# Soft mixture of experts in one block, with the next batch's logits between a batch's mixing steps

**Profile.** How to read it: one execution, slowest core, us unless ns; L and a number is a source line. 1 busy time by engine, 2 the same in 40 slices (tenths; PEclk the granted TensorE clock), 3 DMA queues, 4 the chain that set the end, 5 groups by cost and what they waited for, 6 DMA issues and landing times. The chain is left out here.

```text
span 3201.8 us, 66135 instructions
## 1 busy us (share of the span) xinstructions
PE 2493.0 (78%) x24678; PEld 1417.3 (44%) x24682; DVE 1611.1 (50%) x2639; ACT 1785.8 (56%) x2718; POOL 750.7 (23%) x1058
## 2 busy tenths in 40 slices
PE   5888888860777859956999999999999763557743
PEld 3555555540655636632333333333333653445522
DVE  4767686777445537746455445545542653200121
ACT  2444444443333235536999999999999221325311
POOL 1202020300000006841121122112111035341343
PEclk9999999985888879977999999999999876778866
DMA  6800000001000014464656756664661443455546
GB/s 201 269 21 1 1 2 1 1 3 31 1 0 0 0 22 133 138 153 96 116 108 124 125 97 125 125 113 95 134 124 19 131 131 116 161 180 190 194 147 229
DMA packets 263831, 308.73 MB, mean 96 GB/s; under 512 B 112640, under 2 KB 192016, under 8 KB 263440
## 3 DMA queue, kind: packets, MB, share of 16 engines
q1 hardware_dynamic: 251280, 271.48, 34.1%
q0 software_dynamic: 12288, 33.57, 3.2%
HBM read 157.37 MB, written 147.59 MB: 95 GB/s over the span
## 5 line engine op out<-in xcount | busy, mean ns | idle before, releaser
L1672 ACT ACTIVATE at_PT<-at_pS 128x1024 f32<-128x1024 f32 (+2 forms) x1152 | 1001.9, 1264 | 7.5 <-PE at_pS L1699 7.5
L1530 POOL TENSOR_SCALAR_AFFINE_SELECT at_PT<-at_PT 128x256 f32<-128x256 f32 (+1 forms) x384 | 195.8, 519 | 820.4 <-ACT at_PT L1672 820.1
L1699 PE MATMUL at_pS<-hd_QT,hd_KT 99*32 99x512 bf16 (+3 forms) x5120 | 315.7, 351 | 6.7 <-DVE at_QT L1644 5.2
L1699 PE MATMUL at_pS<-at_QT,at_KT 99*32 99x512 bf16 (+3 forms) x5120 | 314.3, 349 | 2.9 <-issue 1.3
L2243 PE MATMUL tl_bank<-tl_W,tl_xT 128*128 x896 | 241.9, 410 | 70.3 <-issue 53.2
L1717 PE MATMUL at_pO<-at_PT,at_V 128*32 128x512 f32 (+3 forms) x2560 | 284.8, 529 | 0.3 <-POOL at_PT L1530 0.3
L1717 PE MATMUL at_pO<-at_PT,hd_V 128*32 128x512 f32 (+3 forms) x2560 | 284.2, 528 | 0.0
L1620 DVE COPY at_OT<-at_pO 128x512 f32<-128x512 f32 x64 | 44.3, 692 | 474.1 <-PE at_pO L1717 469.6
L1699 PEld LDWEIGHTS at_pS<-hd_QT,hd_KT 99*32 99x32 bf16 x5120 | 108.9, 95 | 269.5 <-ACT at_PT L1672 179.6
L1699 PEld LDWEIGHTS at_pS<-at_QT,at_KT 99*32 99x32 bf16 x5120 | 109.0, 95 | 264.2 <-ACT at_PT L1672 175.2
L482 ACT ACTIVATE la_ft<-la_ft 128x1024 f32<-128x1024 f32 x128 | 135.3, 1057 | 162.1 <-DVE la_ft L335 161.9
(11 more groups left out here) (331 smaller groups left out, 4224.1 us busy)
## 6 DMA issues: line engine op xcount, KB each, us to landing
tl_xin<-rows_in SPq DMA_DIRECT2D x56, 512.0 KB
rows_out<-tl_yout SPq DMA_DIRECT2D x56, 512.0 KB
score_terms<-at_parts SPq DMA_DIRECT2D x60, 384.0 KB, 4.8
rows_in<-la_zeros SPq DMA_DIRECT2D x8, 2048.0 KB, 7.7
rotated_qk<-qk_qkT SPq DMA_DIRECT2D x16, 1024.0 KB, 4.3
at_qk<-rotated_qk SPq DMA_DIRECT2D x60, 256.0 KB, 4.3
rows_in<-la_zeros SPq DMA_DIRECT2D x4, 3072.0 KB, 11.4
values<-qk_rv SPq DMA_DIRECT2D x64, 192.0 KB, 4.6
```

The costliest lines, as they stand in the source:

```text
L1530: nc.gpsimd.affine_select(out=d, in_=d, compare_op=ALU.is_ge, fill=0.0, base=0, pattern=of, channel_multiplier=-1).then_inc(masked, 1)
L1672: nc.scalar.activation(PT[u % 6][:, 0:banks, 0:width], pS[u % 3][:, 0:banks, 0:width], ACT.Exp, scale=HD ** -0.5).then_inc(exp_done, 1)
L1699: last = mm(pS[u % 3][r:r + 32, b, col:col + 512 - off], KT[par][0:KS, h, kb * P + r:kb * P + r + 32], QT[par][0:KS, h, c * 512 + off:(c + ...
```

**Starting point.**

| | before |
|---|---|
| median of 3 runs | 3209.32 us |
| the profiled execution's own time | 3204.45 us |
| its span in the profile | 3201.8 us |
| mean granted TensorE clock | 0.888 |
| PE busy, share of the span | 2493.0 us, 78% |
| DVE busy | 1611.1 us, 50% |
| ACT busy | 1785.8 us, 56% |
| POOL busy | 750.7 us, 23% |
| first sm product with `mu` / last with `SO` | 798.2 us / 1162.6 us |

**Reference program.**

```python
xn = _layernorm(x, ln_gamma, ln_beta)
x_unit = _l2norm(xn, axis=-1)
mu_unit = _l2norm(mu, axis=0)                     # mu: (256, 16 experts, 16 slots)
logits = jnp.einsum('bnd,des->bnes', x_unit * scale, mu_unit)
dispatch = jax.nn.softmax(logits, axis=1)         # over the 2048 tokens
combine = jax.nn.softmax(logits.reshape(B, N, E * S), axis=-1).reshape(B, N, E, S)
slot_in = jnp.einsum('bnd,bnes->besd', xn, dispatch)
h = gelu(jnp.einsum('besd,edh->besh', slot_in, w1) + b1)
slot_out = jnp.einsum('besh,ehd->besd', h, w2) + b2
out = jnp.einsum('besd,bnes->bnd', slot_out, combine)
```

**Patch.**

- The slots' norm (`mu`), and the loads of `mu`, gamma, beta and scale, move to the load stage at the start of the kernel; there they precede the statistics of the first batch in VectorE's order.
- The stage of the statistics and the three blocks of the soft mixture become one unrolled block.
- The work in logits and mixing is cut into units of two tiles (`PB` = 8 to a batch), ("A", b, i) for logits and ("C", b, i) for mixing, with one copy of both tiles' transposes. In the list of units, batch b+1's A units alternate with batch b's C units; two A units are placed in b's serial stretch.
- Row norms are made in parts of 4 or 8 tiles; normalising for later batches is placed at six points of the serial stretches of batches 0 and 1.
- Logits are scaled by ScalarE instead of VectorE; the running maximum by pairs becomes reductions over four tiles; transposes read `XN` directly, and GpSimd's copy is gone.
- Sixteen Gelu calls with bias become one addition of the bias on VectorE and two Gelu calls. Output products of the experts write 32 partitions each (two experts), and `b2` is added by VectorE, in place of a product with `pick`.

```diff
@@ load_and_constants
+            act.dma_start(mu[:, :, :], io["mu"].rearrange("(c p) n -> p c n", p=P)).then_inc(mu_loaded, 16)
...
+            act.wait_ge(ss_ready, 2)
+            nc.scalar.activation(sq[:, 0, :], ty[:, :], ACT.Sqrt).then_inc(root_ready, 1)
+            act.wait_ge(rows_loaded, 48)
...
+            dve.wait_ge(mu_loaded, 16)
+            v.tensor_tensor(sq[:, :, :], mu[:, :, :], mu[:, :, :], ALU.mult).then_inc(ss_ready, 1)
+            dve.wait_ge(sumd, 1)
...
+            v.tensor_tensor(mu[:, :, :], mu[:, :, :], tz[:, :].unsqueeze(1).broadcast_to([P, DC, NS]), ALU.mult)
             dve.wait_ge(x_loaded, 16)
             with dve.Fori(0, TPB) as i:
                 nc.vector.bn_stats(st[:, ds(i, 1), :], X[:, ds(i, 1), :])
@@ soft_mixture
+    UNITS = [("A", 0, i) for i in range(PB)]
+    AHEAD = 2
+    for b in range(B):
+        if b + 1 < B:
+            UNITS += [("A", b + 1, i) for i in range(AHEAD)]
+        for i in range(PB):
+            if b + 1 < B and AHEAD + i < PB:
+                UNITS.append(("A", b + 1, AHEAD + i))
+            UNITS.append(("C", b, i))
...
+    EARLY = PB + PB // 2
+    for w, (lo, hi) in enumerate(((EARLY, 3 * PB), (3 * PB, 4 * PB))):
+        for g in range(lo, hi):
+            XN_AT.setdefault((w, (g - lo) * 6 // (hi - lo)), []).append(g)
...
-            with dve.Fori(0, NT // 4) as q:
-                ...
-            with dve.Fori(0, B) as b:
-                ...
+            newton_rstd(nc, dve, mean[:, :], rstd[:, :], st[:, :, :], ln, ve_ready, root_ready, 0, 2)
...
+            for p in range(PB // 2):
+                normalise(2 * p)
+                normalise(2 * p + 1)
+                if p:
+                    norm(p - 1)
+            normalise(PB)
+            norm(PB // 2 - 1)
+            maxima(0, 0)
+            for g in range(PB + 1, EARLY):
+                normalise(g)
+            maxima(0, 1)
+            norm(part_of(1, 0))
+            maxima(0, 2)
+            maxima(0, 3)
...
+                minus_maximum(0)
+                minus_maximum(1)
+                between(1)
+                minus_maximum(2)
+                between(2)
+                minus_maximum(3)
+                between(3)
...
+                v.tensor_tensor(Hs[:, :, :], pH[:, :, :], b1[:, :].unsqueeze(2).broadcast_to([P, NP, S0]), ALU.add).then_inc(hs_ready, 1)
+                between(5)
...
+                for i in range(PB):
+                    add(b, i)
+                    for q in range(1, QT):
+                        if b + 1 < B and i == max(2 * q + 2 - AHEAD, q - 1):
+                            maxima(b + 1, q)
@@ ScalarE
+            def unit(n):
+                if n + 1 < NU and UNITS[n + 1] != LAST_C:
+                    turned(n + 1)
+                scale_logits(n)
...
+                for a in range(2):
+                    rows = slice(a * HID, (a + 1) * HID)
+                    last = sc.activation(Hp[rows, :, a * S0:(a + 1) * S0], Hs[rows, :, :], ACT.Gelu)
@@ TensorE
+            def unit(n):
+                if n + 1 < NU and UNITS[n + 1] != LAST_C:
+                    turn(n + 1)
+                product(n)
...
-                for h in range(2):
-                    for k in range(4):
-                        mm(pA[h][:, 0:D], Hp[:, h * 4 + k, :], w2[:, h * 4 + k, :], start=(k == 0), stop=False)
-                    last = mm(pA[h][:, 0:D], pick[:, h * P:(h + 1) * P], b2[:, :], start=False, stop=True)
+                for k in range(NP):
+                    h, j = k // 4, k % 4
+                    last = mm(pA[h][32 * j:32 * j + 32, 0:D], Hp[:, k, :], w2[:, k, :], start=True, stop=True)
...
+                for u in rest(b):
+                    unit(UNITS.index(u))
@@ build
-        stage("n2", finish_rstd, keep, st, NT, 2)
         stage("sm", soft_mixture, io, keep, st)
```

More of the change, by code:

```diff
@@ L676, in soft_mixture @@
[L676 to L685, removed]
-    with ExitStack() as sub:
[L687 to L754, removed]
@@ new lines, in soft_mixture @@
+    b1, b2 = mem.sb("b1", [P, NP]), mem.sb("b2", [P, 2, D])
+    ln = {n: mem.sb(f"ln_{n}", [P, NT]) for n in ("t1", "t2", "ve", "var")}
+    XN = [mem.sb(f"XN{u}", [P, TPB, D + 2]) for u in range(3)]
+    L = [mem.sb(f"L{u}", [P, TPB, NS]) for u in range(2)]
+    ss, root, rn, tmp = (mem.sb(n, [P, NT]) for n in ("ss", "root", "rn", "tmp"))
+    junk = mem.sb("junk", [P, 4, D])
+    xT = [mem.sb(f"xT{u}", [P, DC, 2 * P]) for u in range(3)]
+    cm, mrow, ccol = mem.sb("cm", [P, NS]), mem.sb("mrow", [P, NS]), mem.sb("ccol", [P, 2])
@@ new lines, in soft_mixture @@
+    nrm = [mem.sb(f"nrm{u}", [P, TPB]) for u in range(2)]
+    Ed = [mem.sb(f"Ed{u}", [P, 4, NS]) for u in range(2)]
+    si, siT, rsi = mem.sb("si", [P, 2, D]), mem.sb("siT", [P, DC, NS]), mem.sb("rsi", [P, 2])
+    cmq, dg = Ed[0], siT[:, 0, :].rearrange("p (h q) -> p h q", h=2)
+    Hs, Hp = mem.sb("Hs", [P, NP, S0]), mem.sb("Hp", [P, NP, 2 * S0])
+    SO = mem.sb("SO", [P, 2, D])
+    C = [mem.sb(f"C{u}", [P, 2, NS]) for u in range(3)]
+    rs, rr = mem.sb("rs", [P, NT]), mem.sb("rr", [P, NT])
@@ new lines, in soft_mixture, with part_of @@
+    PARTS = [(b, p, n) for b in range(B) for n in [2 if b == 0 else 4] for p in range(PB // n)]
+    def part_of(b, i):
+        return next(k for k, (pb, p, n) in enumerate(PARTS) if pb == b and i // n == p)
+    EARLY = PB + PB // 2
+    XN_AT = {}
+    for w, (lo, hi) in enumerate(((EARLY, 3 * PB), (3 * PB, 4 * PB))):
+        for g in range(lo, hi):
+            XN_AT.setdefault((w, (g - lo) * 6 // (hi - lo)), []).append(g)
+    PARTS_AT = {(0, 2): [part_of(1, 4)], (0, 5): [part_of(2, 0), part_of(2, 4)], (1, 5): [part_of(3, 0), part_of(3, 4)]}
@@ L813, in soft_mixture, with _ @@
         block = sub.enter_context(nc.Block())
+        LOADED = 16 * (6 + E0)
+        @block.sync
+        def _(sp):
+            for dst, src in ((w1[:, 0, :, :], io["w1"][:, 0:P, :].rearrange("e p h -> p e h")),
+                             (w1[:, 1, :, :], io["w1"][:, P:D, :].rearrange("e p h -> p e h")),
+                             (w2[0:HID, :, :], io["w2"].rearrange("(k a) h d -> a h k d", a=2)[0]),
+                             (w2[HID:P, :, :], io["w2"].rearrange("(k a) h d -> a h k d", a=2)[1]),
+                             (b1[0:HID, :], io["b1"].rearrange("(k a) h -> a h k", a=2)[0]),
+                             (b1[HID:P, :], io["b1"].rearrange("(k a) h -> a h k", a=2)[1])):
+                with nc.allow_non_contiguous_dma(reason="a bias as columns, once"):
+                    sp.dma_start(dst, src).then_inc(loads, 16)
+            for e in range(E0):
+                rows = slice(e % 8 * S0, (e % 8 + 1) * S0)
+                sp.dma_start(b2[rows, e // 8, :], io["b2"][e].partition_broadcast(S0)).then_inc(loads, 16)
         @block.vector
@@ new lines, in norm @@
+            def norm(k):
+                b, p, n = PARTS[k]
+                sl = slice(b * TPB + 2 * n * p, b * TPB + 2 * n * (p + 1))
+                dve.wait_ge(squared, b * PB + n * (p + 1))
+                v.tensor_scalar(ss[:, sl], ss[:, sl], 1e-24, None, ALU.max).then_inc(ss_ready, 1)
+                dve.wait_ge(ss_root, k + 1)
+                v.reciprocal(rn[:, sl], root[:, sl])
+                dve.drain()
+                v.tensor_tensor(tmp[:, sl], rn[:, sl], rn[:, sl], ALU.mult)
+                dve.drain()
+                v.tensor_tensor(tmp[:, sl], tmp[:, sl], ss[:, sl], ALU.mult)
+                dve.drain()
+                v.tensor_scalar(tmp[:, sl], tmp[:, sl], -0.5, 1.5, ALU.mult, ALU.add)
+                dve.drain()
+                v.tensor_tensor(rn[:, sl], rn[:, sl], tmp[:, sl], ALU.mult)
+                dve.drain()
+                v.tensor_scalar(rn[:, sl], rn[:, sl], scol[:, 0:1], None, ALU.mult).then_inc(rn_ready, 1)
@@ new lines, in maxima @@
+            def maxima(b, q):
+                dve.wait_ge(l_out, b * PB + 2 * q + 2)
+                v.tensor_reduce(cmq[:, q, :], L[b % 2][:, 4 * q:4 * q + 4, :].rearrange("p t n -> p n t"), AX, ALU.max)
+                v.tensor_reduce(nrm[b % 2][:, 4 * q:4 * q + 4], L[b % 2][:, 4 * q:4 * q + 4, :], AX, ALU.max, negate=True)
+                if q == QT - 1:
+                    dve.drain()
+                    v.tensor_reduce(cm[:, :], cmq[:, :, :].rearrange("p q n -> p n q"), AX, ALU.max).then_inc(cm_ready, 1)
@@ new lines, in add @@
+            def add(b, i):
+                t = b * TPB + 2 * i
+                dve.wait_ge(p_done, UNITS.index(("C", b, i)) + 1)
+                v.reciprocal(rr[:, t:t + 2], rs[:, t:t + 2])
+                dve.drain()
+                for u in range(2):
+                    last = v.scalar_tensor_tensor(X[:, t + u:t + u + 1, :], pL[UNITS.index(("C", b, i)) % 2][:, u:u + 1, :], rr[:, t + u:t + u + 1],
+                                                  X[:, t + u:t + u + 1, :], ALU.mult, ALU.add)
+                last.then_inc(x_ready, 1)
+                dve.drain()
+                for u in range(2):
```

(196 more changed lines are left out.)

246 lines of the change are left out of this document (72 added, 174 removed).

**Estimate beforehand.** TensorE was taken as the bound of the batches, though no engine is full. From 3209 us, 28 came off for the opening and 120 for the batches, and 5 were added for the load stage: 3066 us, between 3040 and 3100.

**Effect.** The edit saved 3.5% of the run time.

The changed kernel takes 3093.47 us (median of 8 runs, 3082.09 to 3103.70) against 3207.99 us (8 runs, 3201.65 to 3210.13): ratio 0.9646, 95% interval 0.9630 to 0.9663, 114.5 us faster. The prediction was 3066 us, 3040 to 3100.

A forecast was written before the change was run, and what follows sets the result against it.

The forecast's parts named there:

- TensorE is the bound and waits most in the serial stretch: In the four batches (375 us), TensorE is busy 284 us and waits most in each batch's 37 us serial stretch.
- Opening: 54 us with batch 0's logits beneath it: Before the batches: Newton rounds 9 us, normalising twelve pairs 23, norms and maxima 22; about 54 us for 82, giving 28.
- Fifty pairs at 2.5 us, 125 us: In the batches, 50 alternating pairs of mixing or logits cost their products' price, 2.5 us each, 125 us.
- Serial stretches: 38 us and three times 30 us, 130 us in all: Each batch's serial stretch takes about 30 us, batch 0's 38 us with twelve pairs' normalising in VectorE's order; four take 130.
- The row maximum, fourteen Gelu calls and the bias products fall away: Each serial stretch loses the 4.4 us row maximum, fourteen of sixteen Gelu calls and the bias products.
- Load stage: 5 us more: At the kernel's start, the slots' 8 us norm precedes the first tiles' statistics, partly under x's transfer: 5 us more.
- The way to the slower side: In the batches, two buffers don't overlap engines: 50 pairs at 5.8 us take 290 us, kernel near 3231; slower: 0.02.

**Why the prediction came near, and where it missed.**

The kernel became 114.5 us faster (3208.0 to 3093.5 us), because the soft mixture takes 335.5 us in place of 454.0 us; the load stage gave some 7 us of it back. The stage has three kinds of parts: the opening, up to batch 0's maximum over the tokens; each batch's serial stretch, from that maximum to `SO`, the experts' output; and each batch's rest, up to the next batch's maximum, with the mixing and the next logits.

Two causes are the largest. First, the opening fell from 107.4 to 55.8 us: twenty of 32 pairs of tiles are no longer normalised in it, and a block of loads (17 us) is gone. Much of that was paid back in the serial stretches: normalising twelve of the twenty pairs in the opening again cost the kernel only 9.5 us. Second, the experts' steps at the end of each batch's serial stretch are short: putting them back alone cost 25.8 us. The alternation of logits and mixing, which gave the change its name, is not a cause that can be measured: with the mixing pairs first and the logits pairs after them the kernel took 3098.1 us.

Undone one at a time, five parts of the change cost 25.8 us (experts), 11.0 us (two of the next batch's logits pairs in the serial stretch), 9.5 us (twelve pairs normalised later), 8.9 us (logits beneath the normalising) and 4.6 us (alternation, not told from none): 60 of 114.5 us. The rest, among it the block of loads, the row maximum of 4.42 us that stood at the head of each serial stretch, and the larger units, is read from the two traces and was not undone.

- **TensorE is the bound and waits most in the serial stretch.** True of the batches, where the rests came out at the price of the products. It was not the whole of the serial stretch: where the next batches' normalising stands in it, VectorE and ScalarE set its length.
- **Opening: 54 us with batch 0's logits beneath it.** Measured 55.8 us. Letting the logits run beneath the normalising is worth 8.6 us: with the logits held back until twelve pairs were normalised the opening took 64.4 us and the kernel 3102.4 us. The other 43 us are work taken out, less what came in: each pair put back into the opening costs 25.4/12 = 2.1 us, which makes some 42 us for twenty (an estimate), and the loads' block took 17 us; against that stand the maxima, which are now reductions of their own (3.1 us a quarter and 1.9 us at the end), and the norms in five parts. No run takes these apart.
- **Fifty pairs at 2.5 us, 125 us.** Measured 35.0 + 34.5 + 36.5 + 20.1 = 126.1 us. The price held for another reason than the order of the pairs. A rest fell by 11 us; of these some 5.5 us come from the two logits pairs that stand in the serial stretch (without them the rests took 41.0, 39.3 and 42.3 us, and the kernel 3104.5 us), about 2.4 us from the alternation (with mixing first and logits after them the rests took 37.5, 38.7 and 37.1 us). The last 3 us fit the larger units (one copy of 512 columns takes 0.60 us, two of 256 took 0.38 us each) and the scaling on ScalarE; no run took these apart.
- **Serial stretches: 38 us and three times 30 us, 130 us in all.** This is the step that missed, by 24 us (its terms add up to 128 us): 50.4, 41.2, 30.3 and 31.8 us, 153.7 us. Batches 2 and 3 agree, but in part by luck. The prediction started from 37 us, a window that begins at the first collecting product (827 us), and took the row maximum off it; that reduction ran from 817.70 to 822.12 us, before the window, and the whole stretch before was 45.8 us. Starting 9 us too low was made up by two things: the output products became 5.7 us shorter, which was not in the sum, and the two logits pairs, for which it added 5 us, cost nothing in batch 2 (30.3 us with them, 30.6 us without) and don't stand in batch 3. For batch 0 the prediction added 8 us for twelve pairs of normalising in VectorE's order, and for batch 1, where eight pairs stand, nothing. It gave the normalising a price in VectorE's order alone. The squares of each pair on ScalarE, the square roots with their function tables and the chain from sum to reciprocal norm stand between the steps too. With the late normalising on VectorE alone left out, the two stretches were 43.6 and 37.8 us and the kernel took 3087.4 us; with normalising, squares and norms of batches 1 and 2 moved to the opening, batch 0's was 32.7 us, and the kernel took 3103.0 us. So about 18 us of batch 0's stretch are this work, against 25.4 us that it costs in the opening: hiding it there gained 8 us, not its length.
- **The row maximum, fourteen Gelu calls and the bias products fall away.** The right terms. The row maximum delayed the next step by 4 us per batch (818.1 to 822.04 us); no run puts it back. One term is missing: the eight output products themselves went from 7.6 us to 1.9 us per batch. With the experts' steps put back as they were, batches 2 and 3 took 12.4 and 12.3 us more, batches 0 and 1 only 3.4 and 2.7 us, since `SO` waits there for VectorE.
- **Load stage: 5 us more.** The linear attention began 6.5 us later (its first normalised tile at 36.87 us against 30.39 us). The soft mixture began at 718.0 us against 710.3 us; in the six other profiles, with the same code ahead of it, it began at 715.2 to 720.2 us, so 5 to 10 us. The slots' vectors arrived at 7.0 us, not ahead of x's 9.4 us by much, and VectorE waited for the chain to end at 15.1 us.
- **The way to the slower side**, two buffers that don't overlap so that a pair costs 5.8 us, did not happen: a pair cost 2.5 us.

In all the prediction took 143 us off, and 114.5 us came: it was within its range although the serial stretches missed by 24 us.

How the missed step looks in the trace: the end of batch 0's serial stretch in the changed kernel, timeline. TensorE had the products done:

```profile
813.41 1.94 PE L1107 MATMUL sm_pA<-sm_w,sm_Hp 128*32 128x256 f32 x16 [2.89 <-ACT sm_Hp L1009]
...
824.28 3.75 PE L1046 MATMUL sm_pL<-sm_SO,sm_xT 128*128 128x256 f32 x8 [4.79 <-DVE sm_SO L897]
```

VectorE meanwhile, waiting for a square root, then making maxima, and only then `SO`:

```profile
812.58 0.88 DVE L785 SCALAR_TENSOR_TENSOR sm_XN<-all_X,all_mean,ex_gamma 128x256 f32<-128x256 f32 x2
813.53 0.88 DVE L789 SCALAR_TENSOR_TENSOR sm_XN<-sm_XN,all_rstd,ex_beta 128x256 f32<-128x256 f32 x2
814.33 0.16 DVE L796 TENSOR_SCALAR sm_ss<-sm_ss 128x8 f32<-128x8 f32 x1
816.91 0.20 DVE L798 RECIPROCAL sm_rn<-sm_root 128x8 f32<-128x8 f32 x1 [2.42 <-ACT sm_root L924]
...
820.47 1.88 DVE L812 TENSOR_REDUCE sm_Ed<-sm_L 128x256 f32<-128x1024 f32 x1
822.27 1.21 DVE L813 TENSOR_REDUCE sm_nrm<-sm_L 128x4 f32<-128x1024 f32 x1
823.39 0.74 DVE L897 TENSOR_TENSOR sm_SO<-sm_pA,sm_b 128x256 f32<-128x256 f32 x2
```

and ScalarE, which had squares and a table load ahead of that root:

```profile
814.45 0.42 ACT L916 ACTIVATE sm_junk<-sm_XN 128x256 f32<-128x256 f32 x1
814.77 0.19 ACT L916 ACTIVATION_READ_ACCUMULATOR sm_junk<-sm_XN 128x1 f32 x1
814.86 0.40 ACT L916 ACTIVATE sm_junk<-sm_XN 128x256 f32<-128x256 f32 x1
815.17 0.19 ACT L916 ACTIVATION_READ_ACCUMULATOR sm_junk<-sm_XN 128x1 f32 x1
815.38 1.28 ACT L924 ACT_TABLE_LOAD   x1
816.67 0.21 ACT L924 ACTIVATE sm_root<-sm_ss 128x8 f32<-128x8 f32 x1
```

The products end at 815.35 us and `SO` is ready at 824.1 us: nearly 9 us in which nothing of the chain ran but the last addition (0.74 us), though TensorE filled part of it with transposes and a logits pair. In batch 1 it is the same: products done at 891.9 us, `SO` at 900.3 us. The stretch needs VectorE and ScalarE only for short steps, but each takes its instructions in order, and a short step behind a long one is as late as the long one.

ScalarE's switch of tables is part of this: a load took 1283 ns, and the activation began 10 ns after it. The Trainium skill, "ScalarE: Activation LUTs", section "What ACT_TABLE_LOAD costs", gives the same 1283 ns for the load, and adds a drain of about 1380 ns to each switch. The trace agrees with the load and shows no such gap around it here: the instruction before ended at 815.17 + 0.19 = 815.36 us, the load began at 815.38 us and the root at 816.67 us. The measured 1.3 us decides.

**What to carry to other kernels.**

When work for later is placed in the gaps of a serial chain, price it on every engine that it touches, helpers such as squares and square roots included, and count how much of it stands ahead of the chain's next step in each engine's order: here twelve pairs' normalising, squares and norms cost 25.4 us in the opening and still 17.7 us in the gaps. Look first at the last steps of a chain, since nothing hides them: fewer and narrower instructions there gave 25.8 us, more than any change of order that was undone alone (4.6 to 11.0 us). A pair of products for which TensorE had idle time within the chain cost little (1.5 us each in batch 0, nothing in batch 2), while alternating two kinds of work that were both bound by TensorE brought nothing that could be measured.

**What the runs showed of the hardware.**

- Products with 32 stationary columns, each writing another quarter of the PSUM partitions than the one before it, overlap: sixteen records took 1.94 us, where the kernel before took 3.78 us for eight with 128 columns, although a single one shows 634 ns in both. That is 0.12 us against 0.47 us each, at a granted clock of 0.50 in both (1.2 GHz). Narrow products that all write the same quarter weren't tried. The Trainium skill, "TensorEngine Tiling (Array Packing)", section "Key Properties", says that different tiles can load weights and multiply in parallel, and under "Theoretical Speedup" allows up to four times for a dimension of 32 or less; the trace agrees, with 3.9.
- A maximum over 1024 fp32 elements per partition took 1.21 us with four results from rows read in order, and 1.90 us with 256 results, each from four elements 1 KB apart; also the final maximum over four such rows took 1.89 us. In all, the maxima over tokens cost VectorE 30.4 us + 7.5 us, against 31.3 us for the running maximum by tiles before. Whether the stride or the number of results makes it longer wasn't tried.
- In the rests the granted clock was 0.94, in batch 0's serial stretch 0.77, in the opening 0.72: it was lower wherever TensorE had waited, as before the change (0.75 in the serial stretch). Two logits pairs placed in a serial stretch raised it: batch 1 had 0.87 with them and 0.70 without, batch 2 0.89 and 0.78, and batch 2's collecting products (64 records) took 14.15 us with them and 16.00 us without. So part of a filled gap comes back as faster products. The rests had no such gain: their clock was 0.94 to 0.96 before the change.
